# Expert stage of a graph-plus-experts layer: products on raw token rows in split halves, with the scale applied behind them

**Trace summary.** The page is one execution under the profiler, slowest core; times in us unless marked ns, Lnnn a source line. Parts: engine busy times, 40 slices in busy tenths (PEclk is TensorE's granted clock), DMA queues, the critical chain, the costliest instruction groups (busy, mean ns, idle before and its releaser), DMA issues. The chain is left out here.

```text
span 2144.6 us, 48219 instructions
## 1 busy us (share of the span) xinstructions
PE 2046.9 (95%) x12043; PEld 1877.5 (88%) x12043; DVE 1698.1 (79%) x5271; ACT 1465.5 (68%) x3799; POOL 1395.8 (65%) x3268
## 2 busy tenths in 40 slices
PE   6999999999999999999999999999999999678886
PEld 5988999999999999999999999999999998566675
DVE  5788888888888888888888888878888887567776
ACT  4777777777777777777777767777777676365563
POOL 2556666667666666666667666666666666535565
PEclk9999999999999999999999999999999999789998
DMA  7001111311111111111111111111111111166674
GB/s 195 28 31 51 43 46 51 117 47 45 44 50 51 47 42 50 51 50 51 43 50 51 50 50 42 47 51 50 47 44 44 51 51 34 57 203 209 217 234 140
DMA packets 92550, 153.03 MB, mean 71 GB/s; under 512 B 17477, under 2 KB 68427, under 8 KB 92274
## 3 DMA queue, kind: packets, MB, share of 16 engines
q1 hardware_dynamic: 74292, 99.22, 16.0%
q0 software_dynamic: 17280, 50.62, 6.2%
q10 hardware_dynamic: 704, 0.10, 0.0%
HBM read 95.71 MB, written 56.92 MB: 71 GB/s over the span
## 5 line engine op out<-in xcount | busy, mean ns | idle before, releaser
L435 PE MATMUL bank<-wT_hi,own_hi 128*128 128x384 f32 x1536 | 513.2, 334 | 2.5 <-ACT bank L661 2.5
L437 PE MATMUL bank<-wT_hi,own_lo 128*128 128x384 f32 x1536 | 513.9, 335 | 0.0
L436 PE MATMUL bank<-wT_lo,own_hi 128*128 128x384 f32 x1536 | 513.1, 334 | 0.0
L449 PE MATMUL bank<-own_hi 128*128 128x512 f32 x768 | 323.2, 421 | 5.6 <-ACT bank L675 5.4
L451 PE MATMUL bank<-own_hi,own_lo 128*128 128x512 f32 x768 | 302.1, 393 | 0.0
L450 PE MATMUL bank<-own_lo,own_hi 128*128 128x512 f32 x768 | 299.7, 390 | 0.0
L435 PEld LDWEIGHTS bank<-wT_hi,own_hi 128*128 128x128 f32 x1536 | 288.4, 188 | 3.1 <-issue 1.9
L436 PEld LDWEIGHTS bank<-wT_lo,own_hi 128*128 128x128 f32 x1536 | 288.3, 188 | 0.0
L437 PEld LDWEIGHTS bank<-wT_hi,own_lo 128*128 128x128 f32 x1536 | 288.3, 188 | 0.0
L682 ACT ACTIVATE bank<-bank,sum_own 128x384 f32<-128x384 f32 x256 | 141.2, 551 | 209.1 <-issue 173.9
L1202 POOL TENSOR_TENSOR own_lo<-hT,own_hi 128x384 fp32r<-128x384 f32 x256 | 261.3, 1021 | 18.3 <-ACT own_hi L725 17.9
(11 more groups left out here) (213 smaller groups left out, 5587.7 us busy)
## 6 DMA issues: line engine op xcount, KB each, us to landing
stage<-buckets SPq DMA_DIRECT2D x71, 388.0 KB
x_in<-in_x_dram SPq DMA_DIRECT2D x128, 192.0 KB, 2.6
x_res<-in_x_dram SPq DMA_DIRECT2D x128, 192.0 KB
adj_in<-in_adj_dram SPq DMA_DIRECT2D x128, 64.0 KB, 2.6
buckets<-pads SPq DMA_DIRECT2D x9, 388.0 KB
out_dram<-out_rows,row_ids POOLq DMA_INDIRECT x142
buckets<-rows,dest_words POOLq DMA_INDIRECT x128, 2.8
w_top<-in_L_ffn_w_dram SPq DMA_DIRECT2D x2, 768.0 KB
```

Of the source, the lines that this page charges most:

```text
L435: pe.matmul(o, hi, w_hi(l, m, c), start=False, stop=False, skip_group_check=True)
L436: pe.matmul(o, hi, w_lo(l, m, c), start=False, stop=False, skip_group_check=True)
L437: last = pe.matmul(o, lo, w_hi(l, m, c), start=False, stop=(c == C - 1), skip_group_check=True)
L449: pe.matmul(own_bank[:], hi, own_w_hi, start=False, stop=False, skip_group_check=True)
```

**Starting point.**

| what | us |
|---|---|
| time, median of 3 runs | 2090.78 |
| profiled execution, its span | 2144.6 |
| TensorE busy | 2046.9 (95%) |
| VectorE busy | 1698.1 (79%) |
| ScalarE busy | 1465.5 (68%) |
| GpSimd busy | 1395.8 (65%) |

**Reference program.**

```python
x = x + _L0_gnn_ref(_layernorm(x, axis=-1), adj, ...)
x = x + _L0_ffn_ref(_layernorm(x, axis=-1), ...)

def _layernorm(x, axis=-1, eps=1e-05):
    m = jnp.mean(x, axis=axis, keepdims=True)
    v = jnp.var(x, axis=axis, keepdims=True)
    return (x - m) / jnp.sqrt(v + eps)

def _L0_ffn_ref(x, enc_w, enc_b, sw_w, sw_b, w1, b1, w2, b2):   # w1 [8,384,64], w2 [8,64,384]
    xt = x.reshape(-1, d)                                      # 16384 tokens
    route_prob = softmax((xt @ enc_w + enc_b) @ sw_w + sw_b)
    route_prob_max, routes = max and argmax of route_prob over the 8 experts
    h = gelu(xt @ w1[e] + b1[e])                               # e = routes[token]
    out = (h @ w2[e] + b2[e]) * route_prob_max
```

**Modification.** The 8 x 384 x 64 values of w1 are centred once, near the end of the first part: TensorE sums them over the 384 rows, VectorE subtracts the mean, and high and low float32r halves are made of them. The rows are no longer normalised in the expert stage: TensorE turns the raw rows, and two more transposes of a broadcast column give the scales along the columns of the turned tile. ScalarE copies the high half out of PSUM, VectorE subtracts it to get the low half; nine float32r products take the place of three float32 products; VectorE multiplies the sum by the scale; ScalarE applies Gelu twice, once to write the high half and once for the low half, and the separate copy to the high half goes. The order of the steps changes too: TensorE turns tile i and does the w1 product of tile i-1 in step i, and the register for the expert is set ahead of the w1 product.

```diff
 # end of the first part
+ def sum_w1():                       # TensorE, in step B + LAG
+     for c in range(C):
+         last = pe.matmul(w1_sums, ones[:], w1_all[:, c, :, :].rearrange("p e r -> p (e r)"), ...)
+     last.then_inc(w1_summed, 1)
+ def centre_w1(c):                   # VectorE, in steps B + LAG to B + LAG + 2
+     dve.scalar_tensor_tensor(columns, w1_sums, -1.0 / D, columns, ALU.mult, ALU.add).then_inc(w1_centred, 1)
+ def low_w1(c):                      # VectorE, in the three steps behind them
+     dve.wait_ge(w1_high_made, c + 1)
+     dve.tensor_tensor(w1_all[:, c, :, :], w1_all[:, c, :, :], w1_parts[:, 0, c, :, :], ALU.subtract)
+ for c in range(C):                  # ScalarE, behind its last step
+     act.wait_ge(w1_centred, c + 1)
+     act.copy(w1_parts[:, 0, c, :, :].bitcast(F32R), w1_all[:, c, :, :]).then_inc(w1_high_made, 1)
 # expert stage, TensorE
  def turn(j, k):
-     pe.wait_ge(n2_act_ready, j + 1)
-     pe.wait_ge(n2_dve_ready, j + 1)
+     pe.wait_ge(tok_loaded[k], 16 // RING * (j - k) + 16)
...
-                                                    n2_rows[k % 2][:, t, c * P:(c + 1) * P], ident[:])
+                                                    tok[k][:, t, c * P:(c + 1) * P], ident[:])
+                            if c == 1:
+                                last.then_inc(turned, 1)
+                        for t in range(T):
+                            last = pe.transpose(last_bank[:, TILE + t * P:TILE + (t + 1) * P],
+                                                tok[k][:, t, SCALE:SCALE + 1].broadcast_to([P, P]), ident[:])
...
  def hidden(j, k):
                         for c in range(C):
-                            last = pe.matmul(o, w1_pick[k % 2][:, c, :, :].rearrange("p h r -> p (h r)"),
-                                             n2T[k % 2][:, c, :], start=(c == 0), stop=(c == C - 1))
+                            pe.matmul(o, w1_part(0, c), tokT_hi[k % 2][:, c, :], start=(c == 0), stop=False)
+                            pe.matmul(o, w1_part(1, c), tokT_hi[k % 2][:, c, :], start=False, stop=False)
+                        pe.wait_ge(low_made, 2 * j + 2)
+                        for c in range(C):
+                            last = pe.matmul(o, w1_part(0, c), tokT_lo[k % 2][:, c, :], start=False, stop=(c == C - 1))
  def step(i, k):
-     turn(i - 1), hidden(i - 2), output(i - 4)
+     turn(i), register of the expert of i - 4, hidden(i - 1), output(i - 4)
 # expert stage, ScalarE
  def step(i, k):
-                        if there(i):
-                            normalise(i, k)
-                        if there(i - 1):
-                            pick_w1(i - 1, k - 1)
-                            copy_first(i - 1, k - 1)
-                        if there(i - 2):
-                            gelu(i - 2, k - 2)
+                        if there(i - 2):
+                            gelu(i - 2, (k - 2) % RING)      # waits for scaled_ready; 128x256 and 64x256
+                        if there(i):
+                            pick_w1(i, k)                    # 128x768 instead of 128x384
+                            high_first(i, k)                 # 128x512 out of PSUM
+                            copy_scales(i, k)                # 128x256 out of PSUM
+                            high_last(i, k)                  # 128x256 out of PSUM
 # expert stage, VectorE
  def step(i, k):
                         if there(i - DEPTH):
                             combine(i - DEPTH, (k - DEPTH) % RING)
                         if there(i):
-                            normalise(i, k)
+                            low_first(i, k)                  # 128x512, waits for high_first
+                            low_last(i, k)                   # 128x256, waits for high_last
                         if there(i - 1):
-                            copy_last(i - 1, k - 1)
+                            scale_hidden(i - 1, (k - 1) % RING)   # 128x256, waits for hidden_done
                         if there(i - 2):
-                            gelu_high(i - 2, k - 2)
-                            gelu_low(i - 2, k - 2)
+                            gelu_low(i - 2, (k - 2) % RING)
                             keep_ids(i - 2, (k - 2) % RING)
```

More of the change, by code:

```diff
@@ L63, in build @@
         ident_r = sb("ident_r", [P, P], F32R)
-        w1_all = sb("w1_all", [P, E, C, R])
+        w1_parts = sb("w1_parts", [P, 2, C, E, R])
+        w1_all = w1_parts[:, 1, :, :, :]
         w2_top = sb("w2_top", [P, E, D], F32R)
@@ L90, in build @@
         ends_done, tiles_ready = sem("ends_done"), sem("tiles_ready")
+        w1_summed, w1_centred, w1_high_made, w1_low_made = map(sem, (
+            "w1_summed", "w1_centred", "w1_high_made", "w1_low_made"))
         gnn_ctx = ExitStack()
@@ L139, in build @@
             x1_t = sb("x1_t", [P, 1], F32, gnn_ctx)
-            enc_in = sb("enc_in", [P, C, R], F32, gnn_ctx)
-            encT = sb("encT", [R, C, P], F32, gnn_ctx)
+            enc_in = x1T[:, 1, 0:C * R].rearrange("p (c r) -> p c r", c=C)
+            encT = x1T[0:R, 0, :].rearrange("r (c p) -> r c p", c=C)
             enc_sum = sb("enc_sum", [R, 1], F32, gnn_ctx)
@@ L145, in build @@
             encb_col = sb("encb_col", [R, 1], F32, gnn_ctx)
-            encb_wide = sb("encb_wide", [R, P], F32, gnn_ctx)
+            encb_wide = x1T[0:R, 2, 0:P]
             swb_all = sb("swb_all", [P, E], F32, gnn_ctx)
@@ L188, in build @@
             key_done, best_done, one_hot_ready = map(sem, ("key_done", "best_done", "one_hot_ready"))
-            carried, first_added, second_added, third_added, counts_ready = map(sem, (
-                "carried", "first_added", "second_added", "third_added", "counts_ready"))
+            first_added, second_added, third_added, counts_ready = map(sem, (
+                "first_added", "second_added", "third_added", "counts_ready"))
             places_done, placed_done, dest_done, ids_done, ids_moved, dest_ready = map(sem, (
@@ L233, in build @@
             twice_of = hT_bank[:, 0:TILES]
+            w1_sums = right_bank[:, 0:E * R]
             route_parts = setup_bank[:, C * P:C * P + (C + 1) * E]
@@ L395, in first_steps @@
                             for c in range(C):
-                                sp.dma_start(w1_all[:, :, c, :], w1[:, c * P:(c + 1) * P, :].rearrange("e p r -> p e r")
+                                sp.dma_start(w1_all[:, c, :, :], w1[:, c * P:(c + 1) * P, :].rearrange("e p r -> p e r")
                                              ).then_inc(ffn_in, 16)
@@ L568, in make_router @@
                             pe.matmul(route_parts[:, c * E:(c + 1) * E], encT[:, c, :], sw_in[:], start=True, stop=True)
-                        pe.matmul(route_parts[:, C * E:(C + 1) * E], encb_wide[:], sw_in[:],
+                        pe.matmul(route_parts[:, C * E:(C + 1) * E], encb_wide, sw_in[:],
                                   start=True, stop=True).then_inc(route_done, 1)
@@ L628, in step @@
                                 aggregate(n, odd)
+                    def sum_w1():
+                        pe.wait_ge(ffn_in, 16 * FFN_LOADS)
+                        pe.wait_ge(rightlo_ready, UNITS)
+                        for c in range(C):
+                            last = pe.matmul(w1_sums, ones[:], w1_all[:, c, :, :].rearrange("p e r -> p (e r)"),
+                                             start=(c == 0), stop=(c == C - 1))
+                        last.then_inc(w1_summed, 1)
                     assert C == 3
@@ L638, in _, with first_steps @@
                     own_products((0, 0, 0), 0, 0)
-                    steps(pe, step)
+                    def first_steps(i, key):
+                        step(i, key)
+                        if i == B + LAG:
+                            sum_w1()
+                    steps(pe, first_steps)
                     pe.wait_ge(table_done, 2)
@@ L803, in step @@
                                 route_odds(compared[0])
-                    act.dma_start(enc_in[:], enc_w.rearrange("(c p) r -> p c r", p=P)).then_inc(route_in, 16)
+                    act.dma_start(enc_in, enc_w.rearrange("(c p) r -> p c r", p=P)).then_inc(route_in, 16)
                     act.dma_start(sw_in[:], sw_w).then_inc(route_in, 16)
@@ L1107, in centre_encoder @@
                         dve.wait_ge(enc_mean_made, 1)
-                        dve.tensor_scalar(encT[:], turned_enc.rearrange("r (c p) -> r c p", c=C), enc_mean[:, 0:1], None,
+                        dve.tensor_scalar(encT, turned_enc.rearrange("r (c p) -> r c p", c=C), enc_mean[:, 0:1], None,
                                           ALU.subtract).then_inc(encT_made, 1)
@@ L1182, in _ @@
                     dve.wait_ge(route_in, 16 * ROUTE_LOADS)
-                    dve.tensor_scalar(encb_wide[:], ones[0:R, :], encb_col[:, 0:1], None, ALU.mult).then_inc(encb_made, 1)
+                    dve.tensor_scalar(encb_wide, ones[0:R, :], encb_col[:, 0:1], None, ALU.mult).then_inc(encb_made, 1)
```

(128 more changed lines are left out.)

3 lines of the change are left out of this document (removed).

**After the run.** Slower: a run takes 3.2% more time than it did.

| what | before | after |
|---|---|---|
| time, median, us | 2091.16 (4 runs, 2089.79 to 2091.81) | 2158.47 (4 runs, 2156.61 to 2159.76) |
| ratio | | 1.0324, 95% interval 1.0312 to 1.0336 |
| profiled execution, span, us | 2144.6 | 2157.2 |
| ScalarE busy, us | 1465.5 | 1517.3 |
| VectorE busy, us | 1698.1 | 1713.8 |

The change costs 67.3 us. The forecast was 2112 us with a range up to 2132 us, so the direction was right and the time lies outside the range.

A forecast was written before the change was run, and what follows sets the result against it. A one-step ScalarE-VectorE loop was taken to bound the expert stage: 3.8 us a tile, 0.35 us more, 71 times, +25 us; with +3 and -5 us, +23 us. Predicted 2112 us, a little under the sum, range 2082 to 2132 us.

The forecast's parts named there:

- The loop: Expert stage: ScalarE's Gelus, pick and copies and VectorE's last low half and scaling wait in turn, 3.6 us per tile unstalled.
- The time of a tile before: Expert stage of the kernel before: VectorE's combining instructions spread over 244 us for 71 tiles, about 3.44 us a tile.
- No engine is full: Expert stage before the change: waits between engines and ScalarE idle time that no semaphore explains fill the rest.
- A third of the stalls on top of the loop: ScalarE's remote and issue idle time, 0.6 us a tile; a third put on the loop, making 3.8 us a tile.
- Nine products and two more transposes not on the path: TensorE in the expert stage: its two more transposes and nine shorter products stay under the added 25 us.
- Centring w1 costs 3 us: End of the first part: centring w1 adds perhaps 3 us.
- the pipeline gives back 5 us: The shorter pipeline and the expert register set earlier give back about 5 us.
- The strongest way to the other side: Expert stage: stalls from TensorE's late issue and waits for normalised rows go, loop only 3.3 us, about 2083 us; faster 0.20.

**Why the direction was right and the time was not.**

The main cause of the slowdown is the order of ScalarE's step. The changed kernel puts the Gelus of tile i-2, which wait for VectorE's scaling, ahead of the copies of tile i, which VectorE needs ahead of its next scaling. So the two engines wait for each other once per step, 3.62 us a tile, where the kernel before runs at TensorE's 2.65 us. With the Gelus put behind the copies, and nothing else touched, the changed kernel took 2095.64 us instead of 2158.47 us. In the profiles 2.6 us of that lie ahead of the expert stage, where the edit changes nothing; so some 60 of the 67.3 us hang on this order.

Step by step:

- **The loop: right, one leg of it by luck.** The forecast named the loop between ScalarE's Gelu, its copies and VectorE's scaling and said 3.6 us a tile without a stall; the trace after has 3.62 us. The forecast went from the first high copy through ScalarE's two other copies to VectorE's last low half. In the trace the way through VectorE's first low half, which the sum left out, is the longer one, by 0.10 us at most: ScalarE's last copy ends at 2004.44 us, and the last low half starts at 2004.54 us, right behind the first. That the way left out costs no more than this was luck. The Trainium skill, page "PSUM — Partial Sum Buffer", section "Engine vs sequencer instructions", says that the queues of ScalarE and VectorE are strictly first in, first out. The runs agree: a Gelu that waited held up the copies behind it, which show no wait of their own (idle before them 0.0 us), and with the Gelus behind them the step fell from 3.62 to 2.71 us.
- **The time of a tile before: wrong, and this is the step that failed.** The forecast took 3.44 us from the spread of VectorE's combining instructions (244 us for 71 tiles) in a profiled execution of 2144.6 us, 53.4 us above the timed median; both times were at hand when it was made. Profiled again, the same kernel had a span of 2088.2 us and those instructions spread over 185.6 us, 2.65 us a tile. So the loop costs 3.62 - 2.65 = 0.97 us a tile, 69 us for 71 tiles, and not 0.35 us a tile. The forecast's own sum with 2.65 us in the place of 3.44 us, and with no stalls added, is 71 x 0.95 + 3 - 5 = 65 us; measured were 67.3 us.
- **"No engine is full": wrong**, for the same reason. Undisturbed, TensorE was busy for 100.00 of 100 us in the middle of the stage and VectorE for 96.03 us. The trace that was read had steps of 2.65 us too, between stalled ones of up to about 6 us; the forecast took the mean over both.
- **A third of the stalls on top of the loop, 0.2 us a tile: wrong.** The trace after has no idle time marked remote or issue on ScalarE's and VectorE's instructions from 1960 to 2060 us. The stalls were a cost of that one execution. The forecast left them whole in the pace before and put a third of them on the pace after. Without that term its sum is 71 x 0.16 + 3 - 5 = 9 us, 0.4% slower. So most of the slowdown that it forecast, 14 of 23 us, came from stalls that weren't there; the mechanism was right, but that it stood so firmly for slower was in part luck.
- **Nine products and two more transposes not on the path: right.** With six of the nine products left out the kernel took 2157.10 us. The two transposes weren't left out in any run; ScalarE's high copy, which needs what TensorE turned, has 0.0 us of idle time before it. Three float32 products of the kernel before took 1.30 us, which at 2.4 GHz (granted clock 1.00) is 4.1 cycles for each of 768 columns; the nine float32r products start 0.12 us apart, which is 1.1 cycles for each of their 256 columns. The first two are 0.2 us apart, so the nine take about 1.1 us, less than the three took. Four of the nine in the timeline of the changed kernel:

```profile
2001.10 0.28 PE L1511 MATMUL bank<-tokT_hi,w_pick 128*128 128x256 f32 x1
2001.22 0.28 PE L1510 MATMUL bank<-tokT_hi,w_pick 128*128 128x256 f32 x1
2001.34 0.28 PE L1511 MATMUL bank<-tokT_hi,w_pick 128*128 128x256 f32 x1
2001.45 0.28 PE L1510 MATMUL bank<-tokT_hi,w_pick 128*128 128x256 f32 x1
```

On the passes the Trainium skill, page "FP8 and Floating Point Precision", section "TensorE Precision Notes", says that true FP32 takes four passes through the array; the 4.1 cycles a column against 1.1 agree.

- **Centring w1 costs 3 us, the pipeline gives back 5 us: the first about right, the second wrong in sign.** Between the second profile of the kernel before and that of the changed kernel the spans differ by 69.0 us: the first transposes start 2.5 us later (though the normalising ahead of them, 0.7 us, is gone), from there to the first combining instruction it takes 5.3 us longer (the first tiles run in the loop too), the spread of those instructions is 60.5 us longer, and what follows the last of them 0.7 us.
- **The strongest way to the other side**, a loop of 3.3 us and an end of the stalls: it gave 2083 us. With half of the pick left out the step was 3.30 us, and the time 2137.39 us, still slower, because the pace to beat was 2.65 us.

With the loop cut the kernel is still slower by 0.29% (0.18% to 0.41%). Its combining instructions spread over 186.1 us against 185.6 us, so the new design gains nothing in the expert stage. Its steady step is even longer, 2.71 us, since VectorE has taken TensorE's place; the last four steps, in which no new rows come in, make up for most of it (6.4 us against 8.6 us). The rest is the filling of the pipeline (3.9 us longer from the first transposes to the first combining instruction, which start 0.2 us earlier) and the end (1.3 us); 3.9 - 0.2 + 0.5 + 1.3 = 5.5 us. What of the filling is due to which instruction wasn't tried.

**What to carry to other kernels.**

Hold the span of a profile against the timed median before any duration is taken from it; where they differ by more than the effect in question, find the steps that run clean (here 2.65 us, beside stalls that no semaphore explains) and take the pace from those. In a step of an in-order engine, put what others wait for first, and what itself waits for a far producer last. A loop between two engines shows in the waits as two entries with one wait per tile each, one in each direction, and its length is the sum of the distances between the starts around it, whatever the engines' busy shares are: here TensorE had the highest share (83%), and 12 us less of its work in 100 us changed nothing (2157.10 against 2158.47 us). The Trainium skill, page "Perfetto Trace Analysis", section "Identifying the Most-Contended Engine", advises to optimise the engine with the highest occupancy first and, for TensorE, to distrust the matmul busy share; the second half holds here. The first would lead to VectorE (77%, against 75% for ScalarE and 74% for TensorE's weight loads), and what gave the time back was the order of ScalarE's step.

**What the runs showed of the hardware.**

The sum of w1 over its rows, three float32 products with 512 columns each (two records for each product), took 5.29 us in the changed kernel and 4.02 us in the kernel with the Gelus behind the copies (timeline, start us, duration us, of the one and then of the other):

```profile
1857.69 5.29 PE L639 MATMUL bank<-w_parts,ones 128*128 128x512 f32 x6
```

```profile
1856.45 4.02 PE L639 MATMUL bank<-w_parts,ones 128*128 128x512 f32 x6
```

The granted clock tells the two apart. In both TensorE had been idle for 3.28 us a little before. In the changed kernel the clock is at 0.50 (1.2 GHz) through the sum but for its end (it is at 0.50 from 1856 us on and at 1.00 from 1863 us on; the last three columns are the granted clock, the DMA share and GB/s):

```profile
1857.00:1858.00 1.00, 1.00 (x5) 1.00 (x6) 0.43 (x2) 0.06 (x1) 0.88 (x2) 0.50 0.00 0
1858.00:1860.00 2.00, 2.00 (x3) 0.70 (x3) 0.35 (x2) 0.48 (x2) 0.89 (x2) 0.50 0.00 0
1860.00:1862.00 2.00, 2.00 (x4) 0.71 (x3) 0.00 (x0) 0.00 (x0) 1.45 (x2) 0.50 0.27 99
```

In the other kernel, in which the sum begins 1.2 us earlier, the mean over the stretch is 0.83: it is at 0.50 from 1853 to 1859 us and at 1.00 from 1860 us on. There the clock had fallen 3 us earlier and came back 4 us earlier; why isn't shown:

```profile
1857.00:1863.00 6.00, 4.89 (x35) 2.31 (x33) 2.15 (x6) 1.05 (x4) 2.98 (x5) 0.83 0.18 66
```

So the same three products cost 5.3 us in the one and 4.0 us in the other, and the first transposes of the expert stage start at 1883.3 us in the one kernel and at 1880.7 us in the other. The edit between the two touches nothing up to there, so these 2.6 us are not a gain of the edit. The kernel before has no sum, and its clock stays at 0.50 from 1856 to 1884 us in its second profile; the 24 router products a little later took 1.51 us there and 0.86 us, at 1.00, behind the sum in both others. So a part of what the sum takes comes back.
